# Two stacked cross-attention layers: keys of two batches at once in fp32r parts, single buffers, and another order of work

**Trace summary.** The page is one execution under the profiler, slowest core; times in us unless marked ns, Lnnn a source line. Parts: engine busy times, 40 slices in busy tenths (PEclk is TensorE's granted clock), DMA queues, the critical chain, the costliest instruction groups (busy, mean ns, idle before and its releaser), DMA issues.

```text
span 1211.4 us, 26800 instructions
## 1 busy us (share of the span) xinstructions
PE 1174.9 (97%) x9280; PEld 1054.2 (87%) x9280; DVE 828.6 (68%) x1618; ACT 913.4 (75%) x3309; POOL 500.9 (41%) x554
## 2 busy tenths in 40 slices
PE   1899999999999999999999999999999999999998
PEld 1788898998898999898999998999988899989886
DVE  4776677766677766677766677766676766776753
ACT  4587777787777787777877777877777877777775
POOL 2444443444443444443443443543533443534422
PEclk7999999999999999999999999999999999999999
DMA  8223311222312223311232212233202223212200
GB/s 283 90 87 95 96 53 60 79 96 96 95 48 67 78 96 96 94 46 62 86 96 96 90 40 69 90 96 96 89 29 75 95 96 95 74 40 79 70 9 18
DMA packets 56059, 98.24 MB, mean 81 GB/s; under 512 B 12652, under 2 KB 43116, under 8 KB 55928
## 3 DMA queue, kind: packets, MB, share of 16 engines
q0 software_dynamic: 9216, 50.34, 12.9%
q1 hardware_dynamic: 46168, 45.69, 11.8%
q10 hardware_dynamic: 544, 0.52, 0.1%
HBM read 80.25 MB, written 16.28 MB: 80 GB/s over the span
## 4 chain that ended last, share of the span: by engine, by line
PE 95%; DVE 2%; DMA 1%; issue 1%; ACT 1%; POOL 0%; POOLq 0%; ACTq 0%
PE turn_ps L878 27%; PE turn_ps L1018 15%; PE score_ps L878 14%; PE c_ps L1002 11%; PE pT_ps L989 9%; PE g_ps L944 9%; PE g_ps L878 7%; PE turn_ps L906 2%; DMA near<-kv_table,row_now 1%; DVE prod L626 0%; DMA kv_table<-kv 0%; ACT probs L485 0%; DVE s L632 0%; POOL near L336 0%; DVE w0kv_lo L745 0%
## 5 line engine op out<-in xcount | busy, mean ns | idle before, releaser
L350 POOL TENSOR_TENSOR probs<-probs,rsum 128x480 f32<-128x480 f32 x256 | 294.3, 1154 | 582.9 <-DVE rsum L721 581.0
L485 ACT ACTIVATE probs<-score_ps,neg_max 128x120 f32<-128x120 f32 x1024 | 355.7, 370 | 3.5 <-DVE neg_max L717 2.6
L495 ACT ACTIVATE pT_sb<-pT_ps 120x512 f32<-120x512 f32 x256 | 154.3, 603 | 103.6 <-PE pT_ps L989 103.6
L485 ACT ACTIVATION_READ_ACCUMULATOR probs<-score_ps,neg_max 128x1 f32 x1024 | 222.4, 217 | 0.0
L717 DVE TENSOR_REDUCE neg_max<-score_ps 128x4 f32<-128x480 f32 x256 | 164.6, 643 | 11.8 <-PE score_ps L878 10.8
L989 PE MATMUL pT_ps<-ident,probs 128*120 128x128 f32 x1024 | 155.3, 274 | 2.1 <-ACT pT_sb L495 1.1
L878 PE MATMUL turn_ps<-x1T_hi,w1q_hi 128*128 128x256 f32 x512 | 152.9, 299 | 0.1
L1018 PE MATMUL turn_ps<-w1o_hi,c_hi 128*128 128x256 f32 x512 | 149.2, 291 | 0.0
L878 PE MATMUL score_ps<-k_hi,q_hi 128*128 128x240 f32 x512 | 143.5, 280 | 1.7 <-ACT probs L485 1.0
L878 PE MATMUL turn_ps<-x1T_hi,w1q_lo 128*128 128x256 f32 x512 | 144.5, 282 | 0.0
L878 PE MATMUL turn_ps<-x1T_lo,w1q_hi 128*128 128x256 f32 x512 | 144.2, 282 | 0.0
(11 more groups left out here) (103 smaller groups left out, 2934.1 us busy)
## 6 DMA issues: line engine op xcount, KB each, us to landing
xT_in<-in_xT SPq DMA_DIRECT2D x32, 256.0 KB, 4.3
x_in<-in_x SPq DMA_DIRECT2D x32, 256.0 KB, 4.4
out<-y SPq DMA_DIRECT2D x32, 256.0 KB, 2.2
kv_table<-kv SPq DMA_DIRECT2D x32, 240.0 KB, 2.4
ctxT_in<-in_ctxT SPq DMA_DIRECT2D x32, 120.0 KB, 4.5
ctx_in<-in_ctx SPq DMA_DIRECT2D x32, 120.0 KB, 5.0
v_sb<-in_w1v SPq DMA_DIRECT2D x1, 1024.0 KB, 5.3
near<-in_w1q SPq DMA_DIRECT2D x1, 1024.0 KB, 8.2
```

The costliest lines, as they stand in the source:

```text
L350: pool.tensor_tensor(p, p, rsum[:, g % 4, :].unsqueeze(2).broadcast_to([P, HG, CTX]), ALU.mult).then_inc(norm_done, 1)
L485: last = act.activation(probs[g % 4][:, h, :], score_ps[g % 2][:, h * CTX:(h + 1) * CTX], ACT.Exp, bias=neg_max[:, g % 4, h:h + 1], accum_ ...
L495: act.activation(pT_sb[0:CTX, hg % 2, :, t * P:(t + 1) * P], pT_ps[0:CTX, :].rearrange("p (h n) -> p h n", h=HG), ACT.Copy).then_inc(pT_do ...
```

**Timings so far.**

- measured: 1213.41 us, median of 3 (1213.28 to 1214.75)
- profiled execution: 1213.25 us, span 1211.4 us, mean TensorE clock 0.993 of full
- TensorE busy: 1174.9 us (97%), 9280 matmuls
- ScalarE busy: 913.4 us (75%)
- VectorE busy: 828.6 us (68%)
- GpSimd busy: 500.9 us (41%)
- chain that ended last: TensorE 95%, VectorE 2%, DMA 1%
- keys (L944): 9.1% of the chain

**Reference program.**

```python
# layer 0: 16 heads of 16; each token sees only the context rows within 1 of its index
q = rmsnorm(x, gamma_q) @ Wq.T;  kn = rmsnorm(ctx, gamma_kv);  k, v = kn @ Wk.T, kn @ Wv.T
w = where(abs(pos - idx) <= 1, square(relu(q k / 4)), 0)
x1 = x + (w / max(w.sum(-1), 1e-6) @ v) @ Wo.T
# layer 1: 16 heads of 64, full softmax over the 120 context rows
q = (rmsnorm(x1) * norm_w) @ wq      # 256 -> 1024
k, v = ctx @ wk, ctx @ wv            # 256 -> 1024
out = x1 + softmax(q k) v @ wo       # 1024 -> 256
```

**Modification.** The keys are taken for two batches side by side (240 columns) in fp32r parts, with the weights split once in the beginning; a pair of batches has four key pieces of two head pairs each. Slots go by pairs of batches. `g_ps` and `turn_ps` become four shared banks with one list of turns. `near`, `prod`, `xT_in` and `ctxT_in` have one buffer each, `y` is gone (the result is written over `x1`), and the large weights are staged elsewhere and in another order. The order of calls is new on every engine.

```diff
-FIRST_SLOT, LAST_SLOT = -1, NB + 1
+FIRST_PAIR, LAST_PAIR = -2, NB // 2 + 1
-        w1k_sb = sb("w1k_sb", [P, DC, E1])
+        w1k_hi, w1k_lo = sb("w1k_hi", [P, DC, E1], F32R), sb("w1k_lo", [P, DC, E1], F32R)
-        xT_in = [sb(f"xT_in{u}", [P, DC, T]) for u in range(2)]
+        xT_in = sb("xT_in", [P, DC, T])
-        ctxT_in = [sb(f"ctxT_in{u}", [P, DC, CTX]) for u in range(2)]
+        ctxT_in = sb("ctxT_in", [P, DC, CTX])
-        near = [sb(f"near{u}", [P, TT, NEIGH, 2, D]) for u in range(2)]
-        prod = [sb(f"prod{t}", [P, NEIGH * D]) for t in range(TT)]
+        near = sb("near", [P, TT, NEIGH, 2, D])
+        prod = sb("prod", [P, NEIGH * D])
-        y = sb("y", [P, TT, D])
+        shared_ps = [turn_ps[0][:, :], turn_ps[1][:, :], g_ps[:, 0:512], g_ps[:, 512:1024]]
...
             def rows_ready(c, u):
-                wait(pool, vprod_done, 2, c - 2, 2)
+                wait(pool, vprod_done, 2, c - 1, 2)
...
             def residual0(c, u):
                 wait(dve, pe_oW, 1, c, 1)
-                wait(dve, y_done, 2, c - 2, 2)
+                wait(dve, y_out, 16, c - 2, 16)
...
             def result(b, u, t):
                 wait(dve, pe_w, 2, b, t + 1)
-                if t == 0:
-                    wait(dve, y_out, 16, b, 0)
-                dve.tensor_tensor(y[:, t, :], turn_ps[BANK[f"w{t}"]][:, 0:D], x1[u][:, t, :], ALU.add).then_inc(y_done, 1)
+                dve.tensor_tensor(x1[u][:, t, :], bank_of(f"w{t}", b)[:, 0:D], x1[u][:, t, :], ALU.add).then_inc(y_done, 1)
...
-            def keys(c, u, k):
-                if first(c) and k == 0:
-                    pe.wait_ge(w1k_in, 16)
...
-                bank = g_ps[:, k * 512:(k + 1) * 512]
-                for n in range(4):
-                    cols = slice((4 * k + n) * P, (4 * k + n + 1) * P)
-                    for ch in range(DC):
-                        last = pe.matmul(bank[:, n * CTX:(n + 1) * CTX], w1k_sb[:, ch, cols], ctxT_in[u][:, ch, :],
-                                         start=ch == 0, stop=ch == DC - 1)
+            def keys(m, q):
+                if first(m) and q == 0:
+                    pe.wait_ge(w1k_done, 1)
+                bank = take_bank(f"K{q}", 2 * m)
+                wait(pe, cT_done, 1, 2 * m + 1, 1)
+                for n in range(2):
+                    cols = slice((2 * q + n) * P, (2 * q + n + 1) * P)
+                    last = split_product(bank[:, n * 2 * CTX:(n + 1) * 2 * CTX],
+                                         [((w1k_hi[:, ch, cols], w1k_lo[:, ch, cols]),
+                                           (cT_hi[:, ch, :, :].rearrange("p a n -> p (a n)"),
+                                            cT_lo[:, ch, :, :].rearrange("p a n -> p (a n)"))) for ch in range(DC)])
                 last.then_inc(pe_k, 1)
```

More of the change, by code:

```diff
@@ L31, with earlier_tenants @@
 EPS0, EPS1, EPS_DEN = 1.1920929e-07, 1e-06, 1e-06
-FIRST_SLOT, LAST_SLOT = -1, NB + 1
[L36 to L49, removed]
+FIRST_PAIR, LAST_PAIR = -2, NB // 2 + 1
+TURNS = [("xT", -1, 0), ("v_1", -1, 1), ("q_0", -1, 0), ("q_1", -1, 1), ("q_2", -1, 0), ("kv0", 1, 3), ("w0",
[4 rows of a table added]
+BANK = {(name, c % 2): bank for name, c, bank in TURNS}
+def earlier_tenants():
+    earlier, last = {}, {}
+    for j in range(FIRST_PAIR, LAST_PAIR + 1):
+        for name, c, bank in TURNS:
+            if 0 <= 2 * j + c < NB:
+                earlier[name, 2 * j + c] = last.get(bank)
+                last[bank] = (name, 2 * j + c)
+    return earlier
+EARLIER = earlier_tenants()
 def first(batch):
@@ L360, in _ @@
             split_xT(0, 0)
[L362 to L392 removed]
+            pool.memset(k_hi[:, 1, :, :].bitcast(F32), 0.0)
@@ new lines, in _, with slot @@
+            pool.memset(k_lo[:, 1, :, :].bitcast(F32), 0.0)
+            def slot(j):
+                live = lambda c: 0 <= 2 * j + c < NB
+                later = lambda c: 1 <= 2 * j + c < NB
+                if live(-4):
+                    normalise(2 * j - 4, 7)
+                if live(-3):
+                    normalise(2 * j - 3, 0)
+                    normalise(2 * j - 3, 1)
+                if later(-1):
+                    root0(2 * j - 1, 1)
+                if live(-1):
+                    rows_ready(2 * j - 1, 1)
+                if live(-3):
+                    normalise(2 * j - 3, 2)
+                if live(-1):
+                    gather_rows(1)
+                if live(-3):
+                    normalise(2 * j - 3, 3)
+                    normalise(2 * j - 3, 4)
+                    normalise(2 * j - 3, 5)
+                if live(-2):
+                    root1(2 * j - 2)
+                if live(-3):
+                    normalise(2 * j - 3, 6)
+                if later(0):
+                    split_ctxT(2 * j, 0)
+                if live(-3):
+                    normalise(2 * j - 3, 7)
+                if later(0):
+                    root0(2 * j, 0)
+                if live(-2):
+                    normalise(2 * j - 2, 0)
+                    normalise(2 * j - 2, 1)
+                if live(0):
+                    row_numbers(2 * j, 0)
+                if live(-2):
+                    normalise(2 * j - 2, 2)
+                if later(0):
+                    split_xT(2 * j, 0)
+                if live(0):
+                    rows_ready(2 * j, 0)
+                if live(-2):
+                    normalise(2 * j - 2, 3)
+                if live(0):
+                    gather_rows(0)
+                if live(-1):
+                    root1(2 * j - 1)
+                if live(-2):
+                    normalise(2 * j - 2, 4)
+                    normalise(2 * j - 2, 5)
+                if later(1):
+                    split_ctxT(2 * j + 1, 1)
+                if live(-2):
+                    normalise(2 * j - 2, 6)
+                if live(1):
+                    row_numbers(2 * j + 1, 1)
+                if later(1):
+                    split_xT(2 * j + 1, 1)
@@ new lines, in more_weights, with slot @@
+            def more_weights():
+                small_high(3, w0o_hi[:, :, :])
+                act.wait_ge(w1k_in, 16)
+                act.activation(w1k_hi[:, :, :], w1k_stage, ACT.Copy).then_inc(w1k_hi_done, 1)
+                act.wait_ge(w1v_in, 16)
+                act.activation(w1v_hi[:, :, :], w1v_stage, ACT.Copy).then_inc(w1v_hi_done, 1)
+                act.wait_ge(k_zeroed, 1)
+            def slot(j):
+                live = lambda c: 0 <= 2 * j + c < NB
+                later = lambda c: 1 <= 2 * j + c < NB
+                if live(-2):
+                    exponentials(2 * j - 2, 1)
+                if live(-3):
+                    pT_copy(2 * j - 3, 7)
+                    c_high(2 * j - 3, 3)
+                if live(-2):
+                    pT_copy(2 * j - 2, 0)
+                    exponentials(2 * j - 2, 2)
+                if live(0):
+                    kv_scaled(2 * j, 0)
+                if live(-2):
+                    exponentials(2 * j - 2, 3)
+                    pT_copy(2 * j - 2, 1)
+                    q_high(2 * j - 2, 3)
+                if live(-1):
+                    out_high(2 * j - 1)
+                if live(-2):
+                    exponentials(2 * j - 2, 4)
+                    pT_copy(2 * j - 2, 2)
+                    exponentials(2 * j - 2, 5)
+                if live(-1):
+                    squares1(2 * j - 1, 1)
+                    v_copy(2 * j - 1, 1, 0)
+                if live(-2):
+                    c_high(2 * j - 2, 0)
+                if live(-1):
+                    normed1(2 * j - 1, 1)
+                if live(-2):
+                    pT_copy(2 * j - 2, 3)
+                if live(0):
+                    layer0_q(2 * j, 0)
+                if live(-1):
+                    x1T_high(2 * j - 1)
+                if live(-2):
+                    exponentials(2 * j - 2, 6)
+                if live(-1):
+                    v_copy(2 * j - 1, 1, 1)
+                if live(-2):
+                    pT_copy(2 * j - 2, 4)
+                    c_high(2 * j - 2, 1)
+                if live(-1):
+                    q_high(2 * j - 1, 0)
+                if later(1):
+                    squares(2 * j + 1, 1)
+                if live(-2):
+                    exponentials(2 * j - 2, 7)
+                if live(-1):
+                    q_high(2 * j - 1, 1)
+                if live(-2):
+                    pT_copy(2 * j - 2, 5)
+                if live(-1):
+                    exponentials(2 * j - 1, 0)
+                    q_high(2 * j - 1, 2)
+                    exponentials(2 * j - 1, 1)
+                if live(-2):
+                    pT_copy(2 * j - 2, 6)
+                    c_high(2 * j - 2, 2)
+                    pT_copy(2 * j - 2, 7)
+                if live(-1):
+                    exponentials(2 * j - 1, 2)
+                if live(-2):
+                    c_high(2 * j - 2, 3)
+                if live(-1):
+                    exponentials(2 * j - 1, 3)
```

(295 more changed lines are left out.)

484 lines of the change are left out of this document (172 added, 312 removed), and 4 rows, old and new, of the table TURNS.

**Estimate beforehand.** TensorE, busy 97% of the span, was taken as the bound: 28 us of key gain takes 1213.4 to 1185.5 us, and about 4.5 us added back gives 1190 us, 8 times in 10 between 1181 and 1207.

**Outcome.** Run time went down by 1.5%.

The changed kernel takes 1196.49 us (median of 4, 1195.62 to 1197.16) against 1213.35 us (median of 4): ratio 0.9854, 95% interval 0.9842 to 0.9866, so it is 16.9 us faster by the medians (1.4%) and 1.5% by the ratio. The profiled execution spans 1195.3 us.

What follows compares the result with a forecast made beforehand.

Steps and rivals of the forecast that it cites:

- the keys' shape on TensorE: Key products on TensorE: a piece takes 1.35 us like scores of that shape, a batch 2.7 us instead of 3.56.
- 0.87 us a batch: Gain expected on TensorE from the cheaper key pieces, 28 us over 32 batches.
- The single buffers: Gathered rows: the 10.8 us gather mostly fits in 15 us or more; result store before x1 is overwritten: tight, VectorE has slack.
- The rival: One-buffer loops stall in-order VectorE and TensorE over 1.75 us a pair; at 2.5 us about 1226 us; slower: 0.16.
- the store at 2.2 us: Result in x1 must be stored, taking 2.2 us, before the sum two batches later overwrites it.
- For all this I add about 4.5 us: One allowance of about 4.5 us for single-buffer loops, the start, and less key work as filler in the last pair.
- the tail: End of the kernel: the last pair leaves less key work as filler; no size of its own.
- the split of the key weights: In the start it replaces a plain load for which TensorE waited 16.4 us; no added cost of its own given.
- the need of both contexts: In the start the pair needs both batches' contexts before its keys; no size of its own.

**Why the prediction was right, and which term was mis-sized.**

The forecast was 1190 us (1181 to 1207), faster; measured were 1196.49 us, 0.9854 of before.

- **Main cause: the keys' shape on TensorE, right.** TensorE bounds the middle of both kernels: it has no gap there before, and after it loses 3.8 us in 28 batches, so its own work decides. The forecast read the price of a key piece from the scores, which have the same 240 columns in fp32r parts: 1.35 us in place of 1.78 us. It takes 1.34 us, so a batch's keys fell from 3.56 to about 2.7 us, some 28 us in 32 batches. With the keys alone turned back into a plain fp32 product of the same columns, all else as changed, the kernel took 1219.19 us, 22.7 us more and 1.0052 of before (1.0034 to 1.0069). That run shows it: without the parts the change is a loss. Of the 22.7 us, 17.4 are the pieces themselves (1.62 us each with 240 plain columns); the other 5 us are further delays of pairs.
- **Both halves are needed.** With the parts but one batch at a time, in the kernel before, the time was 1270.89 us: a matmul with 120 columns took 0.110 us, one with 240 takes 0.112 us, and 24 in a piece took 2.63 us as against 1.78 us plain. The parts gain only because one matmul takes the columns of both batches for the price of one. The Trainium skill (TensorE: Matmul & The Clock Gate, Back-to-back issue gap) says the spacing of such a stream is set by the weight load and the matmul together; the traces fit that in so far as the columns alone do not set the price, but no run here separates the load from the matmul, and its 81 ns for 128 columns is not met: 110 ns was measured with 120.
- **The middle gained more than forecast.** The forecast was 0.87 us a batch. An undisturbed batch went from 36.51 to 35.37 us, 1.14 us: the keys gave about 0.87, and some 0.27 came with the rest of the change. Of the latter some 0.16 us are the pieces behind a mix of values and probabilities: before, three of four mixes were followed by an fp32r product that then took about 0.20 us longer than elsewhere (0.90 us for 0.69, 1.62 for 1.43), now all four by transposes that take 0.14 us longer (0.58 for 0.44). That is read from the traces and was not tried by itself; the other 0.1 us stay open. Delays of some pairs gave 3.8 us back, so that 28 batches saved 28.1 us. That the forecast's 28 us for all 32 batches is so near is in part luck: it had neither the extra gain nor the delays.
- **The single buffers: cheap as forecast, but with less room.** The rival was that the one-buffer loops stall the kernel by over 1.75 us a pair, to about 1226 us. TensorE shows no wait for the gathered rows in the middle and 1.5 us in all for the sum that waits for the stored result; all delays of the middle together are 0.27 us a pair. But the forecast took the store at 2.2 us, and for every second batch it took 4.8 to 6.5 us: VectorE starts the sum within 0.3 us of its landing each time. With the keys as a plain product again TensorE waited for that sum 8 times, 5.2 us in all.
- **The mis-sized term: "For all this I add about 4.5 us".** The term was to hold the start, the tail and the loops. The start alone is 14.9 us longer: TensorE reaches the second batch's transposes at 80.68 us in place of 65.82 us. The forecast named the split of the key weights and the need of both contexts, but priced neither, and it left out what hangs behind: the weights pass one after another through two staging buffers, and the second batch's table, ready at 39.85 us, is sent off only at 44.14 us, behind the value weights' split on GpSimd and the output weights. Asking for the second batch's inputs earlier gave nothing clear of the noise (1195.90 us), since the key weights then came later. With the table sent earlier as well it was 1193.56 us; with the key weights' load and split left out of the changed kernel 1193.08 us; with that, the earlier table and the value weights' low part on VectorE again 1188.90 us, and 9.3 of the 14.9 us were back. So most of the longer start is the staging of the weights and what queues behind it; 5.5 us are not accounted for by any run, and the need of both contexts for the first keys was not tried alone.
- **Idle time there counts more than once.** After TensorE had waited 6.0 us for the scaled keys and values, the granted clock was 0.50 from 40 to 50 us, the lower level of 1.2 GHz, and one piece of 12 key matmuls took 2.9 us in place of 1.34 us. The forecast had no term for this, and no run took it by itself.

In short: the gain of the middle (28.1 us, and 2.9 us in the last batches) minus the longer start (14.9 us) is the measured 16.1 us of the span. The forecast had 28 us of gain in place of 31.0 and 4.5 us given back in place of 14.9; the two errors go opposite ways, and the larger one, the start, put the time above 1190.

**What to carry to other kernels.**

Where TensorE has no gap, price a new product by a row of the same shape in the same trace, and count matmuls as well as columns: here an fp32r matmul cost the same with 120 columns as with 240, so put two batches side by side before splitting a product into parts. A change that moves or splits weights needs a sum of its own for the start: follow the chain to the second unit of work and not only to the first wait, for in a chain of staged loads taking one wait away may only bring up the next. Where a buffer is given up, price the transfer that must land first at its time among the other transfers (4.8 to 6.5 us here) and not at its time alone (2.2 us). Keep a large GpSimd pass out of stretches where VectorE is the one that others wait for.

**What the runs showed of the hardware.**

- fp32r matmuls with 128x128 weights of their own followed each other at 0.110 us with 120 columns and at 0.112 us with 240.
- A plain fp32 product with 960 columns to a piece took 1.78 us in pieces of 120 columns and 1.62 us in pieces of 240. At 240 columns that is 0.405 us a matmul, 3.6 times the 0.112 us of an fp32r one. The Trainium skill (FP8 and Floating Point Precision, TensorE Precision Notes) gives four passes for true fp32; the traces come near.
- A VectorE sum of two SBUF operands took 4.64 us beside a 4.63 us GpSimd subtraction, and 0.42 us without it; in the run with the earlier table and the value weights' low part on VectorE a product that takes 0.96 us elsewhere took 5.38 us beside GpSimd's split of the output weights (4.58 us). The Trainium skill (SBUF — State Buffer, SBUF: two separate sides) describes an exclusive lock on a port pair that the two engines share, held for the whole instruction; the traces agree.
- A TensorE piece right behind the mix of values and probabilities into `c_ps` took longer than the same piece elsewhere: 0.58 us in place of 0.44 us for four transposes, 0.90 us in place of 0.69 us for six fp32r matmuls. From the chain of the kernel before:

```profile
601.12 0.44 PE pT_ps L989 x4
601.56 1.01 PE c_ps L1002 x8
602.57 0.90 PE turn_ps L1018 x6
...
608.10 0.69 PE turn_ps L1018 x6
...
631.45 1.01 PE c_ps L1002 x8
632.46 0.58 PE pT_ps L989 x4
```
